# Row mask seeded into PSUM by ScalarE, with splits on GpSimd, one transpose of the maxima, and a new order

**Profile.** How to read it: one execution, slowest core, us unless ns; L and a number is a source line. 1 busy time by engine, 2 the same in 40 slices (tenths; PEclk the granted TensorE clock), 3 DMA queues, 4 the chain that set the end, 5 groups by cost and what they waited for, 6 DMA issues and landing times.

```text
span 268.7 us, 5425 instructions
## 1 busy us (share of the span) xinstructions
PE 233.8 (87%) x1888; PEld 171.0 (64%) x1888; DVE 190.5 (71%) x426; ACT 109.2 (41%) x230; POOL 98.3 (37%) x160
## 2 busy tenths in 40 slices
PE   0698789979858599999899899998999979999793
PEld 0576777758734358678668577686677646666472
DVE  4867975663695966779969875699968669964351
ACT  1722341014644522236544342064736345753720
POOL 6155513615222331544134443342243324343503
PEclk9999799998998959999999999999999999999999
DMA  6993036655105365510242664300515556010101
GB/s 221 332 343 110 5 59 102 103 97 99 23 13 96 65 103 95 91 19 4 46 76 43 128 103 106 60 2 3 88 33 107 101 124 104 9 42 4 39 2 78
DMA packets 15144, 22.03 MB, mean 82 GB/s; under 512 B 4366, under 2 KB 4750, under 8 KB 15118
## 3 DMA queue, kind: packets, MB, share of 16 engines
q1 hardware_dynamic: 14542, 21.49, 37.7%
q10 hardware_dynamic: 576, 0.21, 0.3%
HBM read 6.73 MB, written 2.10 MB: 33 GB/s over the span
## 4 chain that ended last, share of the span: by engine, by line
PE 62%; DVE 21%; issue 5%; ACT 4%; POOL 3%; DMA 3%; POOLq 0%; SPq 0%; ACTq 0%; DVEq 0%
PE misc_bank L718 10%; PE misc_bank L720 9%; PE misc_bank L719 9%; PE o_bank L826 8%; PE row_bank L777 6%; PE row_bank L773 5%; PE t_bank L803 5%; DVE mx L629 4%; DVE part_rest L617 3%; DVE parts L621 3%; PE misc_bank L725 2%; DMA stack<-in_w_all 2%; PE misc_bank L835 2%; ACT probs L503 2%; DVE parts L620 2%
## 5 line engine op out<-in xcount | busy, mean ns | idle before, releaser
L629 DVE TENSOR_REDUCE mx<-row_bank 128x2 f32<-128x512 f32 (+1 forms) x96 | 64.3, 684 | 22.6 <-PE row_bank L777 22.4
L423 POOL TENSOR_SCALAR_AFFINE_SELECT probs<-probs 128x256 f32<-128x256 f32 (+1 forms) x96 | 46.8, 495 | 79.2 <-ACT probs L503 77.8
L503 ACT ACTIVATE probs<-t_bank 128x512 f32<-128x512 f32 x96 | 54.7, 596 | 26.6 <-PE t_bank L803 23.3
L718 PE MATMUL misc_bank<-w_hi,x_hi 128*128 128x512 f32 (+2 forms) x128 | 49.4, 386 | 1.4 <-DVE x_lo L588 1.0
L719 PE MATMUL misc_bank<-w_lo,x_hi 128*128 128x512 f32 (+2 forms) x128 | 45.7, 357 | 0.0
L720 PE MATMUL misc_bank<-w_hi,x_lo 128*128 128x512 f32 (+2 forms) x128 | 45.6, 357 | 0.0
L777 PE MATMUL row_bank<-stack 96*128 96x128 bf16 (+1 forms) x256 | 37.8, 251 | 0.0
L803 PE MATMUL t_bank<-stack 99*128 99x256 bf16 (+1 forms) x256 | 35.2, 252 | 2.4 <-DMA stack<-m_rows 0.9
L415 POOL TENSOR_TENSOR qk_rot<-qk_rot,rope_sin_part 128x512 f32<-128x512 f32 x16 | 20.5, 1283 | 36.5 <-DVE rope_sin_part L602 36.5
L773 PE MATMUL row_bank<-mask_id,tri_row 128*128 128x256 bf16 (+1 forms) x96 | 31.0, 323 | 3.3 <-DVE mx L629 3.1
L826 PE MATMUL o_bank<-probs,v_ones 128*17 128x128 f32 (+1 forms) x512 | 28.3, 341 | 4.1 <-POOL probs L423 3.9
(11 more groups left out here) (105 smaller groups left out, 345.0 us busy)
## 6 DMA issues: line engine op xcount, KB each, us to landing
stack<-parts SPq DMA_DIRECT2D x192, 64.0 KB, 2.4
stack<-in_w_all SPq DMA_DIRECT2D x4, 512.0 KB, 5.4
out<-fin SPq DMA_DIRECT2D x8, 256.0 KB, 2.3
xs<-in_x SPq DMA_DIRECT2D x3, 512.0 KB, 10.5
stack<-in_w_all SPq DMA_DIRECT2D x2, 580.0 KB, 6.8
probs<-in_w_out SPq DMA_DIRECT2D x2, 512.0 KB, 9.4
xs<-in_x SPq DMA_DIRECT2D x2, 256.0 KB, 3.1
ctx_n<-in_experts_b SPq DMA_DIRECT2D x2, 128.0 KB, 9.5
```

What stands on the lines that cost most here:

```text
L423: pool.affine_select(out=own, in_=own, compare_op=ALU.is_ge, fill=0.0, base=0, pattern=[[0, heads], [1, P]], channel_multiplier=-1).then_i ...
L503: nc.scalar.activation(probs[:, n % 6, :], t_bank[n % 2][:, :], ACT.Exp, scale=SCALE).then_inc(exp_done, 1)
L629: dve.tensor_reduce(m[:, t, h0:h1], row_bank[n_ % 2][:, :].rearrange("p (h n) -> p h n", h=h1 - h0), AX.X, ALU.max).then_inc(row_max, 1)
L718: pe.matmul(bank, hi, rhs_hi, start=(k == 0), stop=False)
```

**Starting point.**

| what | value |
|---|---|
| median of 3 runs | 270.5 us (267.35 to 270.83) |
| profiled execution | 270.42 us, span 268.7 us |
| TensorE matmul (PE) busy | 233.8 us, 87% of the span |
| VectorE (DVE) busy | 190.5 us, 71% |
| ScalarE (ACT) busy | 109.2 us, 41% |
| GpSimd (POOL) busy | 98.3 us, 37% |
| mean granted TensorE clock | 0.966 |

**Computes.**

```python
x: (4, 256, 512) float32           # NB=4 batches, S=256 tokens, E=512, H=32 heads of D=16
xn  = layernorm(x)
qkv = xn @ qkv_w + qkv_b ; q, k = rope(q), rope(k)
scores = einsum('bqhd,bkhd->bhqk', q, k) / 4 + (1 - causal) * -66504.0
s   = (softmax(scores) @ v) @ out_w + out_b
logits = xn @ router_w.T ; gates = softmax over the top 2 of 4 experts
g   = silu(sum_e gates_e * ((xn @ A_e.T) @ B_e.T) * 4)
out = x + s * g
```

**Modification.**

`seed` steps are new: ScalarE copies one of two constant tiles (zeros, and MASK / SCALE above the diagonal; one layout for four heads of the first query block, one for two heads of the second) into the row bank once VectorE has reduced what stood there, and the heads' matmuls add to it; TensorE's mask matmul is gone. Four transposes per row bank run once at the start. The third part of q and k, and all of `msplit`, go from VectorE to GpSimd; `part_rest` gets two buffers. The maxima of both query blocks go through one 128x128 transpose instead of two of 24 rows. The sign of the maxima moves into the stack's constant rows (-1 instead of 1). All tick tables have new values (only one is shown), and `plan` then puts steps of most kinds back in their natural turn.

```diff
 ATTENTION = {
-    ("row", 0): -10, ("row", 1): -4, ("row", 2): 17, ("row", 3): 32, ("row", 4): 40, ("row", 5): 58,
-    ("msplit",): 63, ("mt",): 89, ("tt", 0): 123, ("tt", 1): 134, ("tt", 2): 140, ("tt", 3): 165,
-    ("pv", 0): 171, ("ov", 0): 174, ("tt", 4): 174, ("tt", 5): 174, ("pv", 1): 204, ("ov", 1): 206,
+    ("seed", 0): -37, ("seed", 1): -29, ("rmax", 0): -15, ("row", 0): -14, ("row", 1): -10, ("rmax", 1): -5,
+    ("seed", 2): 1, ("seed", 3): 2, ("rmax", 2): 16, ("rmax", 3): 21, ("row", 2): 22, ("row", 3): 25, ("seed", 4): 26,
+    ("seed", 5): 36, ("rmax", 4): 40, ("rmax", 5): 43, ("msplit",): 47, ("row", 4): 55, ("row", 5): 65, ("mt",): 88,
+    ("tt", 0): 121, ("tt", 1): 123, ("tt", 2): 134, ("tt", 3): 140, ("tt", 4): 156, ("tt", 5): 167, ("pv", 0): 172,
+    ("ov", 0): 184, ("pv", 1): 217, ("ov", 1): 218,
 }
...
@@ gpsimd
+            link(pool.memset(row_seed[:, :, :], 0.0))
+            for i, (heads, t) in enumerate(((4, 0), (2, 1))):
+                own = row_seed[:, i, :].rearrange("p (h n) -> p h n", h=heads)[:, :, t * P:(t + 1) * P]
+                pool.affine_select(out=own, in_=own, compare_op=ALU.is_ge, fill=MASK / SCALE, base=0,
+                                   pattern=[[0, heads], [-1, P]], channel_multiplier=1).then_inc(row_seed_ready, 1)
...
+                if kind == "qkt":
+                    pool.wait_ge(mid_ready, r + 1)
+                    pool.tensor_tensor(pw[:, 2, :, :], rest, pw[:, 1, :, :], ALU.subtract).then_inc(parts_ready, 1)
+                if kind == "msplit":
...
+                    link(pool.tensor_copy(mp[:, 0, :, :], m))
+                    link(pool.tensor_tensor(m_rest[:, :, :], m, mp[:, 0, :, :], ALU.subtract))
+                    link(pool.tensor_copy(mp[:, 1, :, :], m_rest[:, :, :]))
+                    pool.tensor_tensor(mp[:, 2, :, :], m_rest[:, :, :], mp[:, 1, :, :],
+                                       ALU.subtract).then_inc(mp_ready, 1)
@@ scalar
+                if kind == "seed":
+                    n = step[1]
...
+                        act.wait_ge(row_max, n - 1)
+                    nc.scalar.activation(row_bank[n % 2][:, :], row_seed[:, 0 if n % 3 == 0 else 1, :],
+                                         ACT.Copy).then_inc(row_seeded, 1)
@@ vector
-                    link(dve.tensor_copy(pw[:, 1, :, :], rest))
-                    dve.tensor_tensor(pw[:, 2, :, :], rest, pw[:, 1, :, :], ALU.subtract).then_inc(parts_ready, 1)
-                if kind == "row":
+                    dve.tensor_copy(pw[:, 1, :, :], rest).then_inc(mid_ready, 1)
+                if kind == "rmax":
...
-                if kind == "msplit":
@@ tensor
-                    if n >= 2:
-                        pe.wait_ge(row_max, n - 1)
+                    pe.wait_ge(row_seeded, n + 1)
...
-                    pe.matmul(bank[:, :, t * P:(t + 1) * P], tri_row[:, :],
-                              mask_id[:, :].unsqueeze(1).broadcast_to([P, len(heads), P]), start=True, stop=False,
-                              skip_group_check=True)
...
                 if kind == "mt":
-                    for t in range(NT):
-                        last = pe.transpose(misc(step)[0:24, t * 64:(t + 1) * 64].bitcast(BF16),
-                                            m_parts[:, s % 2, t, :, :].rearrange("p a h -> p (a h)"), ident_b[:, :])
+                    pe.transpose(misc(step)[:, 0:64].bitcast(BF16), m_parts[:, s % 2, :],
+                                 ident_b[:, :]).then_inc(misc_full[misc_no[step] % NMISC], 1)
```

More of the change, by code:

```diff
@@ L42 @@
+    ("seed", 5): 36, ("rmax", 4): 40, ("rmax", 5): 43, ("msplit",): 47, ("row", 4): 55, ("row", 5): 65, ("mt",): 88,
+    ("tt", 0): 121, ("tt", 1): 123, ("tt", 2): 134, ("tt", 3): 140, ("tt", 4): 156, ("tt", 5): 167, ("pv", 0): 172,
+    ("ov", 0): 184, ("pv", 1): 217, ("ov", 1): 218,
 }
 ROW = {
-    ("ln_stats", 0): -454, ("ln_stats", 1): -418, ("ln_apply", 0): -408, ("ln_apply", 1): -378, ("xt", 0): -377,
-    ("xt", 1): -366, ("proj", 0, 0): (-359, 1), ("proj", 1, 0): (-358, 5), ("proj", 0, 1): (-326, 4),
@@ L49 @@
[L49 to L53, removed]
@@ L54 @@
-    ("otok", 1, 1): 604, ("delta", 0): 614, ("ctxt", 0, 0): 634, ("ctxt", 0, 1): 635, ("delta", 1): 636,
-    ("wo", 0): (667, 8), ("ctxt", 1, 0): 696, ("ctxt", 1, 1): 739, ("wo", 1): (797, 2),
+    ("ln_stats", 0): -550, ("ln_stats", 1): -519, ("ln_apply", 0): -446, ("ln_apply", 1): -427, ("xt", 0): -404,
+    ("xt", 1): -380, ("proj", 0, 0): (-376, 0), ("proj", 1, 0): (-356, 1), ("proj", 0, 1): (-354, 10),
+    ("proj", 1, 1): (-315, 5), ("qkt", 1, 0): -298, ("stack", 0): -294, ("qkt", 0, 1): -275,
@@ new lines @@
+    ("proj", 0, 2): (-260, 0), ("qkt", 1, 1): -244, ("stack", 3): -238, ("qkt", 0, 0): -233,
+    ("proj", 0, 3): (-213, 3), ("stack", 1): -210, ("stack", 4): -161, ("stack", 5): -90, ("proj", 1, 3): (-89, 11),
+    ("stack", 2): -74, ("proj", 1, 2): (-69, 9), ("stack", 6): -69, ("stack", 7): 2, ("gate_a",): 301,
+    ("gate_b",): 322, ("otok", 0, 0): 362, ("gmt",): 443, ("otok", 0, 1): 536, ("delta", 0): 571, ("otok", 1, 0): 599,
+    ("ctxt", 0, 1): 618, ("otok", 1, 1): 628, ("ctxt", 0, 0): 642, ("delta", 1): 649, ("wo", 0): (673, 10),
@@ L56 @@
+    ("ctxt", 1, 0): 731, ("ctxt", 1, 1): 765, ("wo", 1): (786, 9),
 }
 FIRST = {
[L59 to L67, removed]
+    ("bias",): -1702, ("ln_stats", 0): -1270, ("ln_stats", 1): -1231, ("weights", 0): -1220, ("ln_apply", 0): -1150,
+    ("weights", 1): -1132, ("ln_apply", 1): -1103, ("xt", 0): -1080, ("weights", 2): -1073, ("weights", 3): -1042,
@@ new lines @@
+    ("weights", 4): -1004, ("xt", 1): -998, ("stack", 0): -986, ("proj", 0, 0): (-980, 1), ("stack", 2): -945,
+    ("stack", 1): -944, ("proj", 0, 1): (-941, 16), ("stack", 7): -931, ("weights", 5): -925,
+    ("proj", 1, 0): (-920, 12), ("qkt", 0, 0): -880, ("proj", 1, 1): (-880, 2), ("qkt", 0, 1): -845,
+    ("qkt", 1, 0): -840, ("qkt", 1, 1): -814, ("proj", 0, 3): (-771, 11), ("proj", 0, 2): (-741, 2),
+    ("stack", 3): -738, ("proj", 1, 3): (-717, 7), ("stack", 6): -660, ("proj", 1, 2): (-619, 0), ("stack", 4): -587,
@@ L68 @@
+    ("stack", 5): -414, ("experts",): -288, ("weights", 7): -142, ("weights", 6): -77,
 }
 SECOND = {
[L71 to L74, removed]
@@ L75 @@
-    ("qkt", 0, 0): -205, ("qkt", 0, 1): -204,
+    ("ln_stats", 0): -1378, ("ln_stats", 1): -1204, ("ln_apply", 0): -1104, ("ln_apply", 1): -1096, ("xt", 0): -1059,
+    ("xt", 1): -1031, ("proj", 0, 0): (-814, 7), ("proj", 1, 0): (-677, 23), ("proj", 0, 1): (-410, 8),
+    ("proj", 0, 2): (-346, 10), ("proj", 1, 2): (-345, 14), ("proj", 1, 1): (-304, 13), ("proj", 1, 3): (-241, 0),
+    ("qkt", 1, 1): -213, ("qkt", 0, 1): -200, ("qkt", 1, 0): -187, ("qkt", 0, 0): -182, ("proj", 0, 3): (-175, 7),
@@ L76 @@
 }
 LAST = {
[L79 to L82, removed]
+    ("gate_a",): 5, ("otok", 0, 1): 335, ("gate_b",): 382, ("otok", 0, 0): 424, ("gmt",): 447, ("ctxt", 0, 0): 498,
+    ("delta", 0): 516, ("ctxt", 1, 0): 536, ("otok", 1, 0): 547, ("otok", 1, 1): 551, ("delta", 1): 562,
@@ L83 @@
+    ("ctxt", 0, 1): 573, ("wo", 0): (583, 640, 681, 783), ("ctxt", 1, 1): 794, ("wo", 1): (908, 940, 1012, 1015),
 }
@@ L97, in plan @@
             kind, i = name[0], name[1:]
-            if kind in ("row", "tt"):
+            if kind in ("seed", "row", "rmax", "tt"):
                 step = (kind, 6 * s + i[0])
@@ L120, in plan @@
                 at[step] = 100 * NG * b + tick
-    return sorted(at, key=at.get)
+    order = sorted(at, key=at.get)
+    for kind in ("weights", "ln_stats", "ln_apply", "xt", "seed", "row", "rmax", "msplit", "mt", "mrow", "tt", "pv", "ov",
+                 "gate_a", "gate_b", "gmt", "delta"):
+        in_turn = iter(sorted(step for step in order if step[0] == kind))
+        order = [next(in_turn) if step[0] == kind else step for step in order]
+    return order
 def bass_attention_times_silu_lora(nc, x, w_all, bias, w_out, experts_b, rope, out):
@@ L140, in bass_attention_times_silu_lora @@
     MID = (H - VCUT) * D
-    MASK_ID = 163.0
-    MASK_TRI = MASK / SCALE / MASK_ID
-    assert NT == 2 and WC == 3 * E + ER + NE and MASK_TRI == -1632.0
+    assert NT == 2 and WC == 3 * E + ER + NE
     ORDER = plan(NB, NU)
@@ L191, in bass_attention_times_silu_lora @@
         parts = sb("parts", [P, 6, 4, S], BF16)
-        part_rest = sb("part_rest", [P, E])
+        part_rest = sb("part_rest", [P, 2, E])
         stack = sb("stack", [P, 2, H, S], BF16)
@@ L202, in bass_attention_times_silu_lora @@
         ident_b = sb("ident_b", [P, P], BF16)
-        mask_id = sb("mask_id", [P, P], BF16)
-        tri_row = sb("tri_row", [P, P], BF16)
+        row_seed = sb("row_seed", [P, 2, 512])
         ln_st = sb("ln_st", [P, NT, 6])
@@ L209, in bass_attention_times_silu_lora @@
         neg_half = sb("neg_half", [P, NT, 1])
[L210 to L213, removed]
+        mx = sb("mx", [P, 2, 8, NT])
+        m_parts = sb("m_parts", [P, 2, P], BF16)
+        m_rest = sb("m_rest", [P, 8, NT])
```

(70 more changed lines are left out.)

**After the run.** The edit saved 4.6% of the run time.

The changed kernel takes 257.33 us (median of 4 runs, 255.56 to 258.83) against 270.66 us before; the ratio is 0.9543, 95% interval [0.9447, 0.9639]. The profiled execution took 258.83 us, with a span of 257.1 us. Every ratio here leaves out runs that fell in a slower state of the chip (of before the one at 271.91 us), while medians and ranges include them, so a ratio isn't exactly that of the medians.

What follows compares the result with a forecast made beforehand. The prediction took TensorE to bound the kernel where the change acts. Its terms, 270.5 - 13.4 (mask matmuls) - 1 (transposes) - 2 (overlap) + 3 (seeds, slower splits), gave 257 us, with a range of 248 to 266.

Steps and rivals of the forecast that it cites:

- the mask matmuls are 5% of the chain: TensorE's 96 mask matmuls: counted by the chain of waits as 5% of the 268.7 us span, about 13.4 us saved.
- TensorE is busy for 29.17 of 30 us: Two 30 us stretches mid-kernel: TensorE busy 29.17 and 29.16 us, VectorE under 25, so taking work off TensorE should help.
- the two splits: Third part of q and k moved from VectorE to GpSimd: 2 us saved by overlap; the maxima's four steps slower there.
- The order, counted as nothing: New order of steps: nothing charged or credited, because its cost couldn't be estimated.
- The charge of 3 us for seeds and slower splits: Longer row-bank rounds where rows come bunched, and the four dependent split steps slower on GpSimd: 3 us added for both.
- The way to the other side: ScalarE's in-order queue: seeds waiting for VectorE's reduction delay exps, causal zeroing and `pv`; 0.2 us per seed gives 276 us.
- 13.4 + 1 + 2 - 3: Forecast saving: mask matmuls 13.4 us, saved transposes of the maxima 1, engine overlap 2, less 3 for seeds and slower splits.

**Why the prediction was right, and for a wrong reason.**

The forecast was 257 us and the kernel took 257.33; that the number came out is luck, since errors in it cancelled. The main cause is not the forecast one. **VectorE was relieved by moving the third part of q and k and the split of the maxima to GpSimd, in an order in which that could pay.** With these two splits put back on VectorE and all else as changed, the kernel took 267.6 us. With the mask matmul left on TensorE, it took 265.7 us with the new order alone, 268.4 us with the moves alone and 258.2 us with both, against about 269.4 us with neither (ratios 0.985, 0.998, 0.957 and 1; the first three include the single transpose of the maxima and other small edits).

- *Step that failed: "the mask matmuls are 5% of the chain, so removing them saves 13.4 us".* With the mask matmuls back on TensorE in place of the seeds and all else as changed, the kernel took 258.2 us; with neither mask matmul nor seeds, 253.9 us. So there the mask matmuls cost 4.3 us and not 13.4, and the exchange for seeds brought 0.9 us, less than the runs scatter; with the splits on VectorE it brought nothing either (ratio 0.991 with seeds, 0.985 with mask matmuls). The kernel before was not run without its mask matmuls, so what they cost in the old order stays open. But in the changed kernel with mask matmuls, their share of its own chain was 3.6%, about 9 us, twice what leaving them out saved. The chain of waits names what ended last, and when a piece is taken away, another chain can end almost as late: here one of VectorE's and of the stack's DMA issues, as the traces suggest. The share didn't measure the saving.
- *The reading behind that step: "TensorE is busy for 29.17 of 30 us, so it bounds the kernel".* Between two kernels of equal time (258.2 and 257.3 us), TensorE's busy time differed by 6.3 us, 225.7 against 219.4; and the move of the splits, which takes nothing off TensorE (226.3 us busy without it, 225.7 with it), saved 7.5 us. The Trainium skill, "Perfetto Trace Analysis", section "Identifying the Most-Contended Engine", says that the busy share of matmuls is a poor measure of how close a kernel is to roofline (the best that the engine could do), since matmuls are pipelined, and that the busy share of the weight loads and the arithmetic rate are better. This case's traces agree in part: the weight loads of the kernel before covered only 64% of the span while its matmuls covered 87%, but between the two kernels of equal time the weight loads differed too, 170.6 against 162.4 us.
- *Step that was mis-sized: the two splits, counted as 2 us for the overlap and less than nothing for the maxima.* In the new order both moves together are worth 7.5 us (265.7 to 258.2). The third part of q and k alone is worth 1.5% of the time, the maxima alone 0.2%, both 2.8%. The price of a third part on GpSimd was nearly right (1.28 us estimated, 1.16 measured, against 0.84 on VectorE before), and that it is slower there cost less than VectorE gained: it ran beside VectorE's next work. In the run with both splits on VectorE the chain stayed on VectorE through a whole burst of its work, 15.4 us from the last rotation of a batch to a normalised context of an earlier batch; with both moved the same burst took 13.0 us, and in the next batch 12.7 instead of 15.4.
- *The order, counted as nothing.* Alone it brought 3.7 us (269.4 to 265.7, ratio 0.985 [0.978, 0.993]), and without it the move of the splits brings nothing that can be measured (0.998 [0.994, 1.002]).
- *The charge of 3 us for seeds and slower splits* came out well for the seeds: 257.3 us with them, 253.9 without any mask, 3.4 us for 57.6 us of ScalarE's time. They do lie mostly in ScalarE's slack.
- *The way to the other side, seeds that hold back the exps on ScalarE (276 us),* didn't come about in the new order. With the tables of before, and seeds at the ticks of the change, the kernel took 284.0 us, against 268.4 us with the mask matmul in the same order, and ScalarE's share of the chain was 13% instead of 6%. That fits the risk. But the mean granted clock fell as well, from 0.973 to 0.902, and TensorE was busy for 236.2 us against 228.3 with fewer matmuls; no run separates the two.

Taken one after the other, order, moves and seeds brought 3.7 + 7.5 + 0.9 = 12.1 us, which is the whole change by construction; the ratio 0.954 gives 12.3. Against it the forecast had 13.4 + 1 + 2 - 3 = 13.4: a saving for the mask matmuls that wasn't there took the place of the order, left out, and of the moves, counted as 2 us. What stays open is which part of the order lets the moves pay; with the batches' ticks put back alone the kernel took 286.8 us, which says only that the halves don't fit. The sync queue's 30% of the new chain, where one of the stack's 192 DMA issues takes about 0.6 us, came with the new order (16% with the order alone, nothing in the two runs with all the old tables); what fewer issues would bring wasn't tried.

**What to carry to other kernels.**

When two engines are each busy for over 70% of the span, don't take the chain's share of an operation for what its removal saves: build the kernel with the operation simply left out, and take that difference as the ceiling for any cheaper way to do it in that order. Do this in the kernel before as well as in the changed one; here only the second was done. Work moved off an engine that is second in the chain can be worth more than work taken off the first, even at a higher price per operation, if it then runs beside what came next: here 7.5 us against 0.9. A move and an order of steps must be judged together: here each alone gave at most 1.5%, and both 4.3%.

**What the runs showed of the hardware.**

VectorE's cast to bfloat16, SBUF to SBUF, got slower where GpSimd was already at work. In the changed kernel with the mask matmul back on TensorE, a cast starting at 117.68 us took 0.47 us; the next one met a third part on GpSimd that had begun at 118.56 us and ended at 119.72, and took 1.21 us:

```profile
117.68 0.47 DVE L647 CAST parts<-part_rest 128x512 bf16<-128x512 f32 x1
118.07 0.68 DVE L644 TENSOR_TENSOR part_rest<-misc_bank,parts 128x512 f32<-128x512 f32 x1
118.78 1.21 DVE L647 CAST parts<-part_rest 128x512 bf16<-128x512 f32 x1
```

Nine of the 16 casts of that run were longer than 0.43 us. Each of them began while a GpSimd instruction ran, or with it, and ended 0.28 to 0.29 us after it. The other seven took 0.43 us. Where the cast came first, by 0.05 us, it kept its time, and GpSimd's third part took 1.41 us instead of 1.16:

```profile
172.69 0.43 DVE L647 CAST parts<-part_rest 128x512 bf16<-128x512 f32 x1
...
172.74 1.41 POOL L430 TENSOR_TENSOR parts<-part_rest,parts 128x512 bf16<-128x512 f32 x1
```

The mean cast, in the kernel before, with the new order alone and in that run:

```profile
L620 DVE CAST parts<-part_rest 128x512 bf16<-128x512 f32 x16 | 7.5, 471 | 0.6
...
L626 DVE CAST parts<-part_rest 128x512 bf16<-128x512 f32 x16 | 8.9, 557 | 0.6
...
L647 DVE CAST parts<-part_rest 128x512 bf16<-128x512 f32 x16 | 10.9, 682 | 0.6
```

So of the 3.4 us by which 16 casts grew, the order brought 1.4 (they meet GpSimd's rotation more often), and the move 2.0, which gave a little of its relief back. The subtraction ahead of the cast, which reads PSUM, stayed at 0.68 us. The Trainium skill, "SBUF — State Buffer", section "Who interferes with whom", says that VectorE and GpSimd share one pair of ports, that a cast can take it, and that the one which comes second waits for the other's whole instruction. The trace agrees for the casts that came second: the long one above ended 0.27 us after GpSimd's operation by the rounded times shown, and GpSimd's part waited where it was second.
